# Layer 1's feed-forward split in six and two sequences around the end of its attention, and layer 2's feed-forward in two halves

### What is the reference?

```python
# layer 1, feed-forward (x is the layer-normed input)
S = slot_init * slot_scale
ctx = concat([x, broadcast(S.mean(axis=1))])
h = gelu(ctx @ w1.T + b1)
route_logits = (h @ w2.T + b2) / (abs(tau) + 0.1)
topk_vals, topk_idx = top_k(route_logits, 8)
alpha = sum(softmax(topk_vals)[..., None] * one_hot(topk_idx, 64), axis=-2)
gi = einsum('bts,btd->bsd', alpha, x) / (alpha.sum(axis=1) + 1e-08)
gx = gi @ gru_wih.T + gru_bih
gh = S @ gru_whh.T + gru_bhh
r, z = sigmoid(xr + hr), sigmoid(xz + hz)
n = tanh(xn + r * hn)
S_new = (1.0 - z) * n + z * S
out = einsum('bts,bsd->btd', alpha, S_new @ wv.T + bv) @ wo.T + bo

# layer 2, feed-forward
h = gelu(x @ absmean(W_fc).T)
h = layernorm(h, ln_w, ln_b)
out = h @ absmean(W_proj).T

# the layers
x = x + tanh(g_xattn[1]) * L1_xattn(layernorm(x), ctx_1024)
x = x + tanh(g_ffn[1]) * L1_ffn(layernorm(x))
x = x + tanh(g_xattn[2]) * L2_xattn(ctx_1024, layernorm(x), mask)
x = x + tanh(g_ffn[2]) * L2_ffn(layernorm(x))
```

### Which lines change?

1. Layer 1's feed-forward of sequences 0 to 5 becomes 25 small steps in the list of the attention, placed at units 3 to 43 of the last 48. The GRU's sigmoids are computed as tanh of half the argument. The first two contexts of layer 2 are centred and scaled in the same 48 units, and the first norm of the latents of these six sequences is begun there.
2. Sequences 6 and 7 go through the same helpers behind the attention, alternating with layer 2's first context columns, queries and their norms. Their latents are made after layer 2's first sequence.
3. Layer 2's feed-forward is done for sequences 0 to 3 and 4 to 7. The norm of its input is made for seven sequences during the last sequence of the attention, the ternary weights during the last but one. The sums over the hidden values come from ScalarE's accumulators beside Gelu and Square; the gain `ln_w` goes into the projection's weights and the bias `ln_b` into a row that is added by a matmul.
4. In layer 3's experts the first expert's output and the second's hidden values stand ahead of the routing weights.

```diff
...
+        ROOTS2 = ((0, B - 1), (B - 1, B), (0, 4), (4, B))
+        TURNED_BY = ("dve",) * 5 + ("act", "dve", "act")
...
+        SLOT_FORWARD = [(3, "clear", 0, None), (4, "slots", 0, None), (6, "slots_turned", 0, "dve"),
+                        (8, "slots_bias", 0, "dve"),
+                        (13, "s_residual", 0, None), (15, "s_centre", 0, None), (17, "s_variance", 0, None),
+                        (19, "s_scaled", 0, None), (21, "s_turn", 0, "act"), (23, "s_hidden", 0, "act"),
+                        (26, "s_logits", 0, "dve"), (27, "s_top", 0, None), (28, "s_exp", 0, None),
+                        (29, "s_alpha", 0, None), (31, "s_inputs", 0, "dve"), (31, "s_turned", 0, "act"),
+                        (33, "s_gates", 0, "dve"), (34, "s_gate_n", 0, "dve"), (35, "s_tanh", 0, None),
+                        (36, "s_reset", 0, None), (37, "s_new", 0, None), (38, "s_state", 0, None),
+                        (40, "s_values", 0, "act"), (41, "s_outputs", 0, "act"), (43, "s_out", 0, "dve"),
+                        (25, "c_centre", 0, None), (26, "c_square", 0, None), (30, "c_variance", 0, None),
+                        (32, "c_scale", 0, None), (39, "c_centre", 1, None), (40, "c_square", 1, None),
+                        (42, "c_variance", 1, None), (44, "c_scale", 1, None), (45, "c_bias", 0, None),
+                        (46, "l_mean", 0, None), (47, "l_variance", 0, None)]
 
         FEED_FORWARD_FROM = 10
...
+                        if 2 * NCH * j + u == 2 * NCH * (2 * B - 2) + at:
+                            use(kind, b, k, who)
             while unweighed:
...
                 sp.wait_ge(sem("a2_keys_used"), b - 2)
@@ -657,7 +723,6 @@
             def turn_xn(n):
 
...
-            m.then_inc(sem("ffn1_out"), 1)
...
+            g = LATE1
+            turn_context(0, 0)
+            pe.wait_ge(sem("late_by_dve"), STEP["late_normalised"])
+            turn_tokens(g, 4, 6).then_inc(sem("late_by_pe"), 1)
+            pe.wait_ge(sem("late_by_act"), STEP["late_tokens_copied"])
+            slot_hidden(g, 1, 5).then_inc(sem("late_by_pe"), 1)
+            pe.wait_ge(sem("late_by_act"), STEP["late_hidden"])
+            slot_logits(g, 6).then_inc(sem("late_by_pe"), 1)
+            pe.wait_ge(sem("stages_by_dve"), STEP["latents_ready"])
+            turn_context(0, 1)
             pe.wait_ge(sem("late_loaded"), LATE_LOADS)
-            pe.wait_ge(sem("stages_by_dve"), STEP["latents_ready"])
-            for half in range(2):
-                turn_context(0, half)
             project_queries(0)
             norms(0, 0)
+            pe.wait_ge(sem("late_by_dve"), STEP["late_alpha"])
+            slot_inputs(g, bank(4, D, g.slots), bank(7, D, g.slots)).then_inc(sem("late_by_pe"), 1)
+            turn_alpha(g, 4, 5).then_inc(sem("late_by_pe"), 1)
             turn_queries(0)
+            pe.wait_ge(sem("late_by_dve"), STEP["late_inputs"])
+            for k in range(3):
+                m = slot_gate(g, k, bank(6, D, BANK)[:, k * g.slots:(k + 1) * g.slots])
+            m.then_inc(sem("late_by_pe"), 1)
             carry_queries(0)
+            pe.wait_ge(sem("late_by_dve"), STEP["late_state"])
+            mm(bank(7, D, g.slots), W["f1wv"][:, :], g.state).then_inc(sem("late_by_pe"), 1)
+            pe.wait_ge(sem("late_by_act"), STEP["late_values"])
+            slot_outputs(g, 4, 4).then_inc(sem("late_by_pe"), 1)
+            pe.wait_ge(sem("late_by_act"), STEP["late_alphaT"])
+            pe.wait_ge(sem("late_by_act"), STEP["late_outputs"])
+            slot_out(g, 4, 5).then_inc(sem("late_by_pe"), 1)
+            pe.wait_ge(sem("late_by_dve"), STEP["late_out_taken"])
             for b in range(B):
                 for c in range(13):
                     if c < NCH:
@@ -1057,41 +1185,64 @@
                         turn_values(b - 1)
...
+                    if c == SCALED and b == TERNARY:
+                        pe.wait_ge(sem("stages_by_dve"), STEP["ternary_sums"])
+                        s = fill("ternary", b, 0)
...
+            def turn_half(half):
+                pe.wait_ge(sem("f2_rows_normalised"), half + 1)
+                for i in range(4):
+                    m = pe.transpose(bank(4 - 2 * half, D, HALF)[:, i * T:(i + 1) * T], xn[:, 4 * half + i, :], ident[0:T, 0:T])
+                m.then_inc(sem("f2_tokens_turned"), 1)
+
+            def ternary_project(bb):
+                if bb >= 2:
+                    pe.wait_ge(sem("f2_gelu"), bb - 1)
+                mm(bank(4 + bb % 2, T, BANK), xT2[:, bb * T:(bb + 1) * T], W["f2fc"][:, :]
+                   ).then_inc(sem("f2_hidden_psum"), 1)
+
+            pe.wait_ge(sem("a2_contexts_copied_by_dve"), B)
+            turn_half(0)
             add_totals(B - 1)
             project_values(B - 1)
+            pe.wait_ge(sem("f2_tokens_copied"), 1)
+            ternary_project(0)
+            ternary_project(1)
             turn_values(B - 1)
+            ternary_project(2)
             project_output(B - 1)
-
-            pe.wait_ge(sem("stages_by_dve"), STEP["ternary_sums"])
-            mm(bank(2, 128, 2), ones[:, :], small[:, 16:18]).then_inc(sem("ternary_scale"), 1)
-            turn_xn(3)
-            pe.wait_ge(sem("stages_by_dve"), STEP["ternary_ready"])
-            for bb in range(B):
-                if bb >= 2:
-                    pe.wait_ge(sem("f2_gelu"), bb - 1)
-                mm(bank(2 + bb % 2, T, BANK), xnT[:, bb * T:(bb + 1) * T], W["f2fc"][:, :]
-                   ).then_inc(sem("f2_hidden_psum"), 1)
+            ternary_project(3)
+            for f in range(4):
+                m = mm(bank(3, 1, D), W["f2lnb"][:, f:f + 1], W["f2proj"][:, f, :], start=f == 0, stop=f == 3)
+            m.then_inc(sem("f2_bias_psum"), 1)
+
+            turn_half(1)
+            pe.wait_ge(sem("f2_bias_row"), 1)
+            for half in range(2):
+                mm(bank(6 + half, T, BANK), ones[0:1, 0:T], bias_row2, stop=False)
+            pe.wait_ge(sem("f2_tokens_copied"), 2)
+            for bb in range(4, B):
+                ternary_project(bb)
             for bb in range(B):
                 pe.wait_ge(sem("f2_normalised"), bb + 1)
                 if bb >= 2:
-                    pe.wait_ge(sem("f2_turned"), bb - 1)
+                    pe.wait_ge(sem(f"f2_turned_by_{TURNED_BY[bb - 2]}"), TURNED_BY[:bb - 1].count(TURNED_BY[bb - 2]))
                 for f in range(4):
-                    m = pe.transpose(bank(4 + bb % 2, 128, BANK)[:, f * T:(f + 1) * T],
-                                     big1[0:T, (bb % 2) * 512 + f * 128:(bb % 2) * 512 + (f + 1) * 128],
-                                     ident[0:T, 0:T])
+                    m = pe.transpose(bank(bb % 2, 128, BANK)[:, f * T:(f + 1) * T],
+                                     ternary_hidden(bb)[:, f * 128:(f + 1) * 128], ident[0:T, 0:T])
                 m.then_inc(sem("f2_turned_psum"), 1)
-                pe.wait_ge(sem("f2_turned"), bb + 1)
+                pe.wait_ge(sem(f"f2_turned_by_{TURNED_BY[bb]}"), TURNED_BY[:bb + 1].count(TURNED_BY[bb]))
                 o = bank(6 + bb // 4, T, BANK)[:, (bb % 4) * D:(bb % 4 + 1) * D]
                 for f in range(4):
-                    m = mm(o, big2[:, (bb % 2) * 400 + f * T:(bb % 2) * 400 + (f + 1) * T], W["f2proj"][:, f, :],
-                           start=f == 0, stop=f == 3)
+                    m = mm(o, big2[:, (bb % 2) * 400 + f * T:(bb % 2) * 400 + (f + 1) * T], scaled_proj[:, f, :],
+                           start=False, stop=f == 3)
             m.then_inc(sem("ffn2_out"), 1)
...
+            def expert_output(e):
+                pe.wait_ge(sem("f3_gelu"), 8 * e + 8)
+                if e >= 2:
+                    pe.wait_ge(sem("f3_accumulated"), 2 * (e - 1))
+                for bb in range(B):
+                    o = bank(2 * (e % 2) + bb // 4, T, BANK)[:, (bb % 4) * D:(bb % 4 + 1) * D]
+                    for f in range(4):
+                        m = mm(o, hid[:, f, bb * T:(bb + 1) * T], w3b[:, e, f, :], start=f == 0, stop=f == 3)
+                m.then_inc(sem("f3_out"), 1)
+
...
+            expert_output(0)
+            expert_hidden(1)
             pe.wait_ge(sem("experts_by_dve"), STEP["expert_weights"])
             for bb in range(B):
...
@@ -1186,17 +1349,10 @@
                        W["f3b2"][:, :])
             m.then_inc(sem("experts_by_pe"), 1)
             pe.wait_ge(sem("experts_by_dve"), STEP["expert_biases_taken"])
...
+            g = LATE1
             copy_context(0, 0)
+            act.wait_ge(sem("late_by_pe"), STEP["late_turned"])
+            copy_tokens1(g, bank(6, D, 2 * T)).then_inc(sem("late_by_act"), 1)
+            act.wait_ge(sem("late_by_pe"), STEP["late_hidden_psum"])
+            gelu1(g, bank(5, NSLOT, 2 * T)).then_inc(sem("late_by_act"), 1)
+            act.wait_ge(sem("late_by_dve"), STEP["late_shifted"])
+            act.activation(g.rest, g.rest, ACT.Exp).then_inc(sem("late_by_act"), 1)
             copy_context(0, 1)
...
+            def gelu(bb):
```

(205 more changed lines are left out.)

688 lines of the change are left out of this document (410 added, 278 removed).

### What did one profiled run look like?

One profiled execution on the slowest core, in us unless ns is written; L12 is line 12 of the kernel. 1 busy time (PEld: TensorE's weight loads), 2 busy tenths in 40 slices (PEclk: granted clock), 3 DMA queues, 4 the chain that ended last, 5 costly groups with the idle time before them and its releaser, 6 DMA issues.

```text
span 2430.3 us, 44289 instructions
## 1 busy us (share of the span) xinstructions
PE 2111.2 (87%) x18336; PEld 1334.5 (55%) x18336; DVE 1565.5 (64%) x2316; ACT 1197.6 (49%) x2300; POOL 567.6 (23%) x202
## 2 busy tenths in 40 slices
PE   4799988998899995369999999999999999657688
PEld 2466656675566664234555555555555555435576
DVE  5566666666777764657686868778686756355621
ACT  1354544455455553046575748485756665112233
POOL 1110011011111100244444535354444232000000
PEclk6799989998999997579999999999999999757799
DMA  5444433353254522100000000000000000105100
GB/s 89 67 80 76 65 49 45 53 74 56 50 73 58 72 29 68 22 0 1 14 1 14 1 2 12 1 13 1 13 1 13 1 13 1 37 1 164 40 1 7
DMA packets 100067, 83.63 MB, mean 34 GB/s; under 512 B 43217, under 2 KB 95314, under 8 KB 99482
## 3 DMA queue, kind: packets, MB, share of 16 engines
q1 hardware_dynamic: 99002, 80.65, 19.5%
q10 hardware_dynamic: 864, 0.15, 0.1%
HBM read 41.04 MB, written 0.41 MB: 17 GB/s over the span
## 4 chain that ended last, share of the span: by engine, by line
PE 56%; DVE 26%; ACT 7%; issue 6%; POOL 2%; DMA 1%; DVEq 0%; ACTq 0%; SPq 0%; POOLq 0%
PE psum L655 54%; DVE M L2085 6%; DVE n L2015 4%; DVE arena L1815 3%; ACT arena L1395 2%; DVE arena L2070 2%; POOL rk L1560 1%; ACT arena L1294 1%; DVE stat L2096 1%; DVE arena L1810 1%; ACT arena L1244 1%; DVE n L2016 1%; DVE M L2104 1%; PE psum L794 1%; ACT arena L1248 1%
## 5 line engine op out<-in xcount | busy, mean ns | idle before, releaser
L1294 ACT ACTIVATE arena<-psum 121x800 f32<-121x800 f32 (+2 forms) x400 | 335.3, 840 | 348.8 <-PE psum L655 344.8
L1560 POOL TENSOR_TENSOR rk<-n,exponents 121x16 f32<-121x16 f32 (+1 forms) x112 | 346.9, 3098 | 499.2 <-DVEq L2017 499.0
L1395 ACT ACTIVATE arena<-psum,rk 121x100 f32<-121x100 f32 (+2 forms) x1248 | 311.8, 362 | 69.3 <-POOL rk L1560 50.7
L1810 DVE CUSTOM_DVE_ANT_0 arena<-psum,arena 100x722 bf16<-100x722 f32 x256 | 225.2, 907 | 142.0 <-PE psum L655 136.7
L655 PE MATMUL psum<-qeff,xkT 128*121 128x400 f32 (+2 forms) x832 | 299.3, 502 | 5.5 <-DVEq L2075 4.5
L1815 DVE TENSOR_REDUCE arena<-psum 100x1 f32<-100x722 f32 x256 | 225.1, 906 | 108.6 <-PE psum L655 106.3
L655 PE MATMUL psum<-arena 121*9 121x100 f32 (+3 forms) x6928 | 285.3, 258 | 7.4 <-ACT arena L1485 4.8
L655 PEld LDWEIGHTS psum<-qeff,xkT 128*121 128x121 f32 (+2 forms) x832 | 150.3, 183 | 157.3 <-issue 116.9
L655 PE MATMUL psum<-late,xkT 128*121 128x512 f32 (+2 forms) x448 | 227.5, 633 | 6.3 <-DVEq L2075 3.1
L655 PEld LDWEIGHTS psum<-arena 121*9 121x9 f32 (+3 forms) x6928 | 181.6, 97 | 66.6 <-ACT arena L1485 9.3
L1420 ACT ACTIVATE arena<-arena,kbias 121x1600 f32<-121x1600 f32 (+1 forms) x88 | 142.8, 1627 | 131.1 <-DVE arena L2119 129.5
(11 more groups left out here) (446 smaller groups left out, 3101.5 us busy)
## 6 DMA issues: line engine op xcount, KB each, us to landing
ctxT<-in_ctxT SPq DMA_DIRECT2D x17, 722.0 KB, 4.9
arena<-arena SPq DMA_DIRECT2D x48, 181.5 KB, 5.7
late<-arena SPq DMA_DIRECT2D x48, 181.5 KB, 6.4
arena<-arena SPq DMA_DIRECT2D x48, 179.5 KB, 7.3
late<-arena SPq DMA_DIRECT2D x48, 179.5 KB, 6.6
arena<-in_e_W SPq DMA_DIRECT2D x2, 2048.0 KB, 12.6
early<-in_ctxT SPq DMA_DIRECT2D x5, 722.0 KB, 5.9
ctxk<-in_ctx SPq DMA_DIRECT2D x5, 665.5 KB
```

Of the source, the lines that this page charges most:

```text
L1294: act.activation(P3[0:r, d % PROBS, :].rearrange("p (a k) -> p a k", a=2), slot(s, r, GROUP), ACT.Exp).then_inc(ring.emptied["act"], 1)
L1395: i = act.activation(S_all[0:r, c, h * T:(h + 1) * T], bank(2 * s + k // 4, r, GROUP)[:, (k % 4) * T:(k % 4 + 1) * T], ACT.Copy, scale=rk[ ...
L1560: pool.tensor_tensor(rk[0:r, at, :], n2[0:r, at, :], exponents[0:r, 0, :], ALU.pow).then_inc(sem("a2_norms_inverted"), 1)
L1810: i = dve.tensor_tensor_reduce(masked[:, n % 2, :, :], slot(s, T, KQ), mask_rows[:, k0:k0 + 2 * KQ].rearrange("p (a k) -> p a k", a=2), 1. ...
```

### What were the times without the change?

| | |
|---|---|
| median of 3 runs | 2435.18 us (2433.98 to 2444.17) |
| the profiled execution | 2432.14 us |
| its span | 2430.3 us |
| TensorE (PE) busy | 2111.2 us, 87% |
| VectorE (DVE) busy | 1565.5 us, 64% |
| ScalarE (ACT) busy | 1197.6 us, 49% |
| GpSimd (POOL) busy | 567.6 us, 23% |

### What was expected?

The change was taken to act where TensorE does not set the pace and engines work one after another. Layer 1 -64, layer 2's feed-forward -34 and layer 3 some -5 make -103: 2332 us, range 2303 to 2364.

### What happened to the run time?

New time over old: 0.968, so faster.

| | before | changed |
|---|---|---|
| median | 2439.11 us (2433.98 to 2444.17, 4 runs) | 2361.02 us (2357.94 to 2364.11, 4 runs) |
| ratio | 1 | 0.968, 95% interval 0.965 to 0.971 |
| profiled execution, span | 2432.14 us, 2430.3 us | 2358.81 us, 2357.0 us |

A forecast was written before the change was run, and what follows sets the result against it.

The forecast's parts named there:

- 15 us for TensorE's added work: Layer 1's attention: six sequences' feed-forward work moved inside costs TensorE 35.45 x 0.57 x 3/4, 15 us.
- 3 for waits: Layer 1's attention: waits in the ring, the one order of the added steps, cost 3 us.
- VectorE had room: Layer 1's attention: VectorE, busy for 24.29 of 60 us, can take the moved steps.
- bad case: Layer 1's attention: steps placed before their input is ready stop TensorE and lower its clock; 125 us, giving 2439.
- 47 us were forecast: Between layer 1's attention and layer 2's loop: the last two sequences' chain with latents, first queries, two GpSimd powers; 77.5 go.
- 7 us less for GpSimd's operations: Layer 2's first sequence: GpSimd's two operations of 3.44 us leave its chain, -7.
- 3 more for the late latents: Layer 2's first sequence: the late latents put 3 us into its chain.
- 4 more for projections of the feed-forward: Layer 2's attention: projections that now stand ahead of the last output add 4 us.
- 37 us were forecast: Layer 2's feed-forward after its last residual: norm 3.5, turning and projecting 5.5, eight steps of 3.3, residual 1.3; 74.8 before.
- 5.5 were forecast: Layer 2's feed-forward: turning and projecting after the last sequence's norm takes 5.5 us.
- The eight turn-and-project steps: Layer 2's feed-forward: eight steps, still alternating between engines, take 3.3 us each.
- 5 us were forecast: Layer 3's experts: the first expert's output waited for the routing; that wait is filled, some 5 us go.

### Why the prediction had the direction right and the gain a third too large

**Main cause of the gain.** Two stretches in which the engines worked one after another were cut: from layer 1's attention to layer 2's loop 129.2 us became 53.9, and layer 2's feed-forward went from 74.8 to 32.0. The second stands by itself: put into the old kernel alone, the halved feed-forward took off 42.0 us (2435.1 to 2393.1). Of the first, 56.4 us were given back, since layer 1's attention grew from 940.0 to 996.4; all other parts of the change together added some 32 us (2393.1 to 2361.0). The gain was 78 us (2439.1 to 2361.0) where 103 were forecast, and the measured time lies 3 us inside the range's upper end of 2364.

**The step that failed: what the attention would pay.** The prediction gave 15 us for TensorE's added work and 3 for waits, and said that VectorE had room. It took the room from a mean of 60 us, 24.29 us busy in 880 to 940. The steps begin near 870, and that mean lies mostly over the end of the last attention item. These are the first 30 us of the steps' place in the kernel before (stretch, its length, then the busy us and instructions of PE, PEld, DVE, ACT and POOL, the granted clock, DMA share and GB/s):

```profile
870.00:880.00 10.00, 9.21 (x139) 6.05 (x141) 8.28 (x17) 4.30 (x6) 0.00 (x0) 1.00 0.01 3
880.00:890.00 10.00, 10.00 (x175) 6.94 (x164) 6.53 (x9) 6.59 (x8) 0.29 (x2) 1.00 0.06 12
890.00:900.00 10.00, 9.49 (x160) 6.40 (x158) 7.85 (x12) 5.83 (x8) 2.65 (x3) 1.00 0.05 10
```

VectorE (DVE) was busy for 22.7 of these 30 us, and for 9.9 of the 40 behind them. From the value projection of the last item to the end of that attention the changed kernel took 131.6 us and the one before 76.5, that is 55.1 more. TensorE's work, counted at full speed (busy time x granted clock), grew by 12.7 (67.3 to 80.0), close to the 15 forecast; its idle time by 15.3 (8.2 to 23.5), where 3 were forecast; and 27.1 us (1.0 to 28.1) are what half speed added to its busy time (busy time x (1 - clock)), for which the prediction had no term except in its bad case. So the term of 3 us for waits is the one that was too small, by its size and by the half speed that it left out.

**What holds TensorE up is several things, each behind the other.** Parts of the added work were left out, and the whole kernel was measured against the changed one's 2361.0 us. With VectorE's wide added operations cut to a column it took 2346.1 us, 15 less. With TensorE's added float32 matmuls replaced by small bf16 ones (10.7 us less of work) it took 2359.3 in a single run, 2 less; with the two context loads cut short 2358.9, again 2 less, and neither is to be told from nothing. VectorE's operations, the loads and a short clearing together gave 22 (2338.9), and TensorE's matmuls on top 40 (2320.8). The single gains add up to 19 and the joint one is 40 (the short clearing of the context tile, in it, was not run alone): none of the causes taken away alone stands for the 56 us. Where the clock falls differs too: with VectorE's first four steps narrow the time was the same (2358.6), and the clock fell at the clearing, ahead of anything that was changed; in the changed kernel's trace the same stall left it at 1.00. The last of these runs keeps 18 us over the attention of before (8.6 idle, 5.3 of work, 4.4 of half speed); where its waits come from stays open.

**Part of the growth is not layer 1's feed-forward.** With its steps moved behind the attention the kernel took 2395.3 us, so standing inside is worth about 34 us by the medians (22 between the two traced executions). But that attention still took 96.7 us where it took 76.5 before, with only the clearing, the contexts' preparation and the slots' own values added; one wait of TensorE for a DMA is 6.9 us of these 20. GpSimd and VectorE also hold each other up. This is the changed kernel's timeline ahead of its last heads (start us, us, engine, line, operation):

```profile
978.94 3.47 POOL L1768 TENSOR_TENSOR ctxk<-ctxk,w_lnxg 128x1536 f32<-128x1536 f32 x1 [8.01 <-DVEq L2039]
...
980.12 2.31 DVE L2048 TENSOR_SCALAR stat<-stat 100x6 f32<-100x6 f32 x1
...
982.49 4.22 POOL L1770 TENSOR_TENSOR ctxk<-ctxk,w_lnxb 128x1536 f32<-128x1536 f32 x1
983.46 4.05 DVE L2052 TENSOR_TENSOR wideA<-xn 100x768 f32<-100x768 f32 x1
987.55 0.95 DVE L2056 TENSOR_REDUCE stat<-wideA 100x6 f32<-100x768 f32 x1
988.54 0.17 DVE L2057 TENSOR_SCALAR stat<-stat 100x6 f32<-100x6 f32 x1
988.86 0.58 DVE L2281 COPY arena<-psum 128x400 f32<-128x400 f32 x1
```

The 6-column operation takes 2.31 us (0.17 elsewhere) and ends with GpSimd's operation of the moment (980.12 + 2.31 = 982.43, 978.94 + 3.47 = 982.41); the 768-column product takes 4.05 (0.95 elsewhere) and ends 0.8 us after GpSimd's next one (987.51, and 982.49 + 4.22 = 986.71). Together they are 5.2 us longer than elsewhere, on the chain. The last heads (L2281) stand behind these operations in VectorE's order, and TensorE waited 6.2 us for them. The Trainium skill's page "GPSIMD Engine Reference", section "Specifications", says that GpSimd's SBUF interfaces are shared with VectorE, with contention for VectorE's instructions that run in a 2-port mode or have two SBUF inputs. The trace agrees for the product, which has two SBUF inputs; of which kind the 6-column operation was no run here tells.

**What remains between attention and layer 2: right in its sum.** 47 us were forecast between the attention's residual and the loop, and from the one residual at 996.41 to the last of the feed-forward at 1043.53 it is 47.1; in the runs that changed only the attention it is 47 to 50. The forecast gave this as one estimate for the whole chain, so whether its single steps fit stays open.

**Layer 2's attention: 0 forecast, 5.5 us less measured.** The forecast was 7 us less for GpSimd's operations, 3 more for the late latents and 4 more for projections of the feed-forward put ahead of the last output. The 4 did not come: in the old kernel with the halved feed-forward alone the way to layer 2's last residual is 1171.3 us, against 1171.2 before.

**Layer 2's feed-forward: the sum near, by two errors against each other.** 37 us were forecast and 32.0 measured. The norm took 3.1 us with the residual ahead of it (3.5 forecast) and the last residual 1.3 (1.3). Turning and projecting, with the sums over the hidden values, took 11.1 us (2089.99 to 2101.05) where 5.5 were forecast. The eight turn-and-project steps were priced at the old 3.3 us and took 2.13, 16.5 us in all where 26.4 were forecast. In the kernel before, the granted clock was 0.50 in 2158 to 2185 us, over these steps; in the changed one it was 0.51 in 2095 to 2099 us, with TensorE busy for all 4 us, and 1.00 from 2099 us to their end. The eight projecting matmuls of one step last 1.12 us in place of 2.03. The Trainium skill's page "TensorE: Matmul & The Clock Gate", section "What's actually happening", says that the granted clock has two levels, 1.2 and 2.4 GHz, set by how busy TensorE has been recently; 2.03 and 1.12 us for the same eight matmuls are this case's measure of the two levels.

**Layer 3's experts: near.** 5 us were forecast, and all that stands behind the feed-forward took 6.2 less. The first expert's output alone began 11.2 us sooner behind it (124.5 us in place of 135.7), and what follows that start took 5.0 us more (113.7 in place of 108.6).

**The bad case** named in the prediction (every step in the one order of the list stops TensorE and lowers its clock) is what happened, to less than half of its size: the attention grew by 56 us where the bad case had 125 and the sum had 18.

### What carries over to other kernels?

Work that was moved into a busy stage paid three prices here: its own work on the engine that is full, the waits that it brings to every other engine's order, and what half clock adds; they were 12.7, 15.3 and 27.1 us. Take the room of the second engine from stretches as short as the placing of the steps, not from a mean over the whole, and look at what queues and shared ports the moved work uses. When one cause taken away gives nothing, take away two: stalls on parallel engines can hide each other, as TensorE's matmuls did here (2 us alone, 18 once the others were gone).

### What did the runs show of the hardware that was not expected?

- A 6-column operation of VectorE took 2.31 us and a 16-column one 2.02 us, beside GpSimd operations of 3.4 to 4.2 us on 1536 columns; they take 0.17 to 0.18 us otherwise.
- A stall in which TensorE lost about 1.5 us of 4 was followed by half speed for some 20 us in one trace (866 to 887 us, the kernel with VectorE's first four steps narrow), and by none in the changed kernel's trace, which has the same stall at the same place of the list. In 872 to 884 us of the first, at clock 0.50, TensorE was busy for 4.00 us of every 4.
- On SyncE's queue, in the kernel with VectorE's operations narrow, the second of two context loads held up what stood behind it for 8.4 us (4.33 and 4.06 us of issue); the first, just before it and of the same shape, took 1.4 us (0.55 and 0.80).
